# Causal-attention masks, row extremes and reciprocals of the feed-forward block on other engines

### What is the reference?

```python
def _causal_attention(nx, Wqkv, bqkv, Wo, bo):
    ...
    scores = jnp.einsum('bqhd,bkhd->bhqk', q, k) / jnp.sqrt(jnp.float32(HEAD_DIM))
    causal = jnp.tril(jnp.ones((S, S), bool))
    scores = jnp.where(causal, scores, jnp.finfo(scores.dtype).min)
    attn = jax.nn.softmax(scores, axis=-1)
    out = jnp.einsum('bhqk,bkhd->bqhd', attn, v).reshape(B, S, D)
    return out @ Wo + bo
```

### What does the change do?

PE no longer writes the masks. DVE adds them: one instruction for each head reads the scores in PSUM, multiplies by -1, combines with the mask (taken from SBUF, f32), writes back in place and reduces to a row extreme, and signals for each head. ACT takes the exponential with a scale of -1 and waits for each head. POOL raises the sums to the power -1 (128x4 for each group) and copies them to 8 columns a head, in place of DVE's reciprocals. The copy of the transposed probabilities of group 0, pair 1, goes from DVE to ACT, and PE's outputs of group 2 go ahead of the transposition of the reciprocals.

```diff
@@ -46,6 +46,7 @@
 FT = FF // P
 EPS = 1e-5
 MASKED = -1e30
+FAR = 3e38
 CLIP_LO, CLIP_HI = float(np.exp(np.float32(-11.0))), float(np.exp(np.float32(11.0)))
 
 
@@ -185,6 +186,7 @@
     fpT = arena_x[:, 2048:4096].rearrange("p (b j n) -> p b j n", b=2, j=8)
     fmx, fden = sb("fmx", [P, 2, 4]), sb("fden", [P, FG, 4])
     frd = sb("frd", [P, 4, FG, FD])
+    frc, minus = sb("frc", [P, FG, 4]), sb("minus", [P, 4])
     foT, frT = sb("foT", [P, P]), sb("frT", [P, P])
 
     gate_w = sb("gate_w", [P, E])
@@ -271,7 +273,7 @@
                               ALU.subtract, ALU.mult).then_inc(done, 1)
 
 
-    p_warm, p_mask, p_idle, p_half = sems("p_warm p_mask p_idle p_half")
+    p_warm, p_mask, p_idle, p_half, p_minus, g_rc = sems("p_warm p_mask p_idle p_half p_minus g_rc")
     a_W, a_wv, a_V, a_vsb = sems("a_W a_wv a_V a_vsb")
     a_qk, a_rot, a_sum, a_S, a_max, a_exp, a_rden, a_prob, a_PT, a_pT, a_PV = sems(
         "a_qk a_rot a_sum a_S a_max a_exp a_rden a_prob a_PT a_pT a_PV")
@@ -674,12 +676,9 @@
                 pe.wait_ge(f_std, stacked(g))
                 wait(pe, g_exp, 4 * (g - 1) + 2 * p + 2)
                 for hh in (2 * p, 2 * p + 1):
-                    pe.matmul(PS[:, SB + hh, 0:S], ident16[:], mask16[:, 0:2, :], start=True, stop=False,
-                              skip_group_check=True)
-                for hh in (2 * p, 2 * p + 1):
                     r = slice(32 * hh, 32 * hh + 32)
                     last = pe.matmul(PS[:, SB + hh, 0:S], f_st[r, g, 0:P], f_st[r, g, P:3 * P],
-                                     start=False, stop=True, skip_group_check=True)
+                                     start=True, stop=True, skip_group_check=True)
                 last.then_inc(g_S, 1)
 
             def group_probs(g, p):
@@ -729,10 +728,10 @@
             group_outputs(1)
             group_probs(3, 0)
             group_probs(3, 1)
+            group_outputs(2)
             pe.wait_ge(g_rd, FG)
             pe.matmul(PS[:, SB, 0:P], frd[:].rearrange("p h g d -> p (h g d)"), ident,
                       start=True, stop=True).then_inc(g_F, 1)
-            group_outputs(2)
             group_outputs(3)
             pe.wait_ge(f_std, FG)
             pe.wait_ge(m2_x2b, 1)
@@ -910,11 +909,11 @@
 
             def group_exp(g, p):
 
-                act.wait_ge(g_max, 2 * g + p + 1)
                 wait(act, g_PT, 2 * (g - 2) + p + 1 if g >= 2 else 0)
                 for hh in (2 * p, 2 * p + 1):
+                    act.wait_ge(g_max, 4 * g + hh + 1)
                     act.activation(fs[:, g % 2, hh, :], PS[:, SB + hh, 0:S], ACT.Exp,
-                                   bias=fmx[:, g % 2, hh:hh + 1], accum_out=fden[:, g, hh:hh + 1]).then_inc(g_exp, 1)
+                                   bias=fmx[:, g % 2, hh:hh + 1], scale=-1.0, accum_out=fden[:, g, hh:hh + 1]).then_inc(g_exp, 1)
 
             def group_copy(g, p):
 
@@ -930,6 +929,7 @@
             group_exp(1, 0)
             group_copy(0, 0)
             group_exp(1, 1)
+            group_copy(0, 1)
             group_copy(1, 0)
             group_exp(2, 0)
             group_exp(2, 1)
@@ -1080,15 +1080,11 @@
                 last.then_inc(f_std, 1)
 
             def group_max(g, p):
-                hs = slice(2 * p, 2 * p + 2)
                 dve.wait_ge(g_S, 2 * g + p + 1)
-                dve.tensor_reduce(fmx[:, g % 2, hs], PS[:, SB + 2 * p:SB + 2 * p + 2, 0:S], AX.X, ALU.max,
-                                  negate=True).then_inc(g_max, 1)
-
-            def group_factors(g):
-
-                dve.wait_ge(g_exp, 4 * g + 4)
-                dve.reciprocal(frd[:, :, g, :], fden[:, g, :].unsqueeze(2).to_broadcast([P, 4, FD])).then_inc(g_rd, 1)
+                for hh in (2 * p, 2 * p + 1):
+                    dve.tensor_tensor_reduce(PS[:, SB + hh, 0:S], PS[:, SB + hh, 0:S], const[:, C_MASK:C_MASK + S],
+                                             -1.0, FAR, ALU.add, ALU.min, fmx[:, g % 2, hh:hh + 1])\
+                       .then_inc(g_max, 1)
 
             def group_copy(g, p):
 
@@ -1112,19 +1108,14 @@
             group_max(0, 1)
             stack(3)
             group_max(1, 0)
-            group_factors(0)
             values()
             group_max(1, 1)
-            group_copy(0, 1)
             group_max(2, 0)
-            group_factors(1)
             group_max(2, 1)
             group_copy(1, 1)
             group_max(3, 0)
-            group_factors(2)
             group_max(3, 1)
             group_copy(2, 1)
-            group_factors(3)
             group_copy(3, 0)
             dve.wait_ge(g_frT, 1)
             dve.wait_ge(g_O, FG)
@@ -1202,6 +1193,7 @@
             pool.memset(idle[:], 0.0).then_inc(p_idle, 1)
             pool.memset(half[:], -0.5).then_inc(p_half, 1)
             pool.memset(euler[:], float(np.e))
+            pool.memset(minus[:], -1.0).then_inc(p_minus, 1)
             pool.memset(ones[:], 1.0).then_inc(x_ones, 1)
             pool.wait_ge(p_half, 1)
             ln_rstd(pool, ln_c)
@@ -1274,6 +1266,12 @@
 
             pool.wait_ge(ln_2.first, 1)
             pool.tensor_tensor(resid[:, 0, :], x2[:, 0, :], rows[:, 1, :], ALU.add).then_inc(m2_x2b, 1)
+            pool.wait_ge(p_minus, 1)
+            for g in range(FG):
+                pool.wait_ge(g_exp, 4 * g + 4)
+                pool.tensor_tensor(frc[:, g, :], fden[:, g, :], minus[:], ALU.pow).then_inc(g_rc, 1)
+                pool.wait_ge(g_rc, g + 1)
+                pool.tensor_copy(frd[:, :, g, :], frc[:, g, :].unsqueeze(2).to_broadcast([P, 4, FD])).then_inc(g_rd, 1)
             ln_rstd(pool, ln_3)
 
             pool.wait_ge(d_w, 1)
```

### Where does the old version spend its time?

The page is one execution under the profiler, slowest core; times in us unless marked ns, Lnnn a source line. Parts: engine busy times, 40 slices in busy tenths (PEclk is TensorE's granted clock), DMA queues, the critical chain, the costliest instruction groups (busy, mean ns, idle before and its releaser), DMA issues.

```text
span 138.5 us, 3059 instructions; the slowest of 8 cores (137.4 to 138.5 us)
## 1 busy us (share of the span) xinstructions
PE 126.6 (91%) x1172; PEld 91.1 (66%) x1172; DVE 85.6 (62%) x188; ACT 70.9 (51%) x177; POOL 75.5 (55%) x73
## 2 busy tenths in 40 slices
PE   6967989999999989999999999978989999999980
PEld 2436768997788766567657756644745565799970
DVE  0475898978867765428868867575299763343232
ACT  3042967564874448543552450400598875465640
POOL 2316564999999698899699599934100001110001
PEclk9999999999999999999999999999999999999998
DMA  4999999400000589960000000000000000000000
GB/s 115 171 268 268 311 310 304 156 5 2 0 0 5 121 259 316 290 233 2 5 2 5 0 5 0 0 5 0 0 0 0 5 5 0 5 0 0 0 0 19
DMA packets 5214, 11.04 MB, mean 80 GB/s; under 512 B 840, under 2 KB 2256, under 8 KB 5200
## 3 DMA queue, kind: packets, MB, share of 16 engines
q1 hardware_dynamic: 4768, 10.33, 25.2%
q10 hardware_dynamic: 432, 0.52, 1.6%
HBM read 10.79 MB, written 0.07 MB: 78 GB/s over the span
## 4 chain that ended last, share of the span: by engine, by line
PE 52%; issue 13%; DVE 12%; POOL 8%; ACT 6%; DMA 6%; SPq 2%; POOLq 0%; DVEq 0%; ACTq 0%
PE PS L573 7%; PE PS L616 7%; DMA arena_a<-in_pack 6%; PE PS L513 4%; DVE xrd L1040 4%; PE PS L629 3%; POOL kT L1199 3%; POOL kT L1197 3%; PE PS L481 3%; PE PS L470 2%; PE PS L461 2%; PE PS L503 2%; ACT f_hi L907 2%; DVE arena_x L1036 2%; ACT arena_x L916 2%
## 5 line engine op out<-in xcount | busy, mean ns | idle before, releaser
L886 ACT ACTIVATE arena_x<-PS 128x1024 f32<-128x1024 f32 x16 | 15.5, 1024 | 16.7 <-PE PS L573 16.7
L1036 DVE TENSOR_SCALAR arena_x<-arena_x 128x1024 f32<-128x1024 f32 x16 | 15.3, 979 | 10.6 <-ACT arena_x L886 10.6
L573 PE MATMUL PS<-qS,kT 32*128 32x256 f32 x256 | 16.1, 387 | 0.7 <-POOL kT L1199 0.3
L616 PE MATMUL PS<-arena_x,xv 128*32 128x256 f32 x256 | 15.4, 381 | 0.4 <-DVE arena_x L1036 0.4
L573 PEld LDWEIGHTS PS<-qS,kT 32*128 32x128 f32 x256 | 12.6, 184 | 4.2 <-issue 3.1
L115 PE MATMUL PS<-idle 128*128 128x512 bf16 x44 | 12.0, 415 | 1.3 <-POOL idle L1202 1.3
L1216 POOL TENSOR_TENSOR arena_a<-arena_a 128x512 f32<-128x512 f32 x8 | 10.2, 1277 | 5.2 <-DVE arena_a L999 5.2
L616 PEld LDWEIGHTS PS<-arena_x,xv 128*32 128x32 f32 x256 | 8.0, 110 | 6.6 <-DVE arena_x L1036 1.2
L1249 POOL TENSOR_TENSOR xs<-arena_x 128x512 f32<-128x512 f32 x8 | 11.3, 1432 | 0.6 <-DVE arena_x L1036 0.6
L954 ACT ACTIVATE k_t<-PS,arena_a 128x128 f32<-128x128 f32 x32 | 9.1, 365 | 5.0 <-PE PS L755 5.0
L1249 POOL TENSOR_TENSOR xs_b<-arena_x 128x512 f32<-128x512 f32 x6 | 9.7, 1631 | 3.5 <-DVE arena_x L1036 3.5
(11 more groups left out here) (177 smaller groups left out, 289.8 us busy)
## 6 DMA issues: line engine op xcount, KB each, us to landing
arena_a<-in_experts SPq DMA_DIRECT2D x8, 514.0 KB, 9.8
arena_a<-in_pack SPq DMA_DIRECT2D x2, 512.0 KB, 9.5
arena_x<-in_pack SPq DMA_DIRECT2D x4, 256.0 KB, 10.7
arena_a<-in_pack SPq DMA_DIRECT2D x3, 256.0 KB, 9.1
xwq<-in_pack SPq DMA_DIRECT2D x1, 512.0 KB
x_wo<-in_pack SPq DMA_DIRECT2D x1, 512.0 KB
f_wqk<-in_pack SPq DMA_DIRECT2D x1, 512.0 KB
ctx_tok<-in_pack ACTq DMA_DIRECT2D x1, 256.0 KB, 3.3
```

The lines of the kernel that those rows point to most:

```text
L573: last = pe.matmul(PS[:, SB + i, c * S:(c + 1) * S], kT[r, n, part, ks], qS[r, n % 2, part * S:(part + 1) * S], start=(part == 0), stop=(p ...
L616: last = pe.matmul(PS[32 * i:32 * i + 32, out_bank(n), part * S:(part + 1) * S], xv[:, 2 * j + c, 4 * n + i, part, :], xp[:, s % 2, i, c, ...
L886: act.activation(xp[:, s % 2, 2 * m:2 * m + 2, :, :].rearrange("p i c n -> p (i c n)"), PS[:, SB + 2 * m:SB + 2 * m + 2, :].rearrange("p a ...
L1036: dve.tensor_scalar(p, p, CLIP_LO, CLIP_HI, ALU.max, ALU.min).then_inc(x_clip, 1)
```

### What were the times without the change?

| | us |
|---|---|
| time, median of 3 runs | 140.25 (139.91 to 140.31) |
| the profiled execution's own time | 140.24 |
| its span, slowest core | 138.5 |
| PE busy | 126.6 |
| DVE busy | 85.6 |
| ACT busy | 70.9 |
| POOL busy | 75.5 |

### Faster or slower?

The kernel now needs 1.9% more time.

The changed kernel took 142.93 us in the median, against 140.20 us before in the same runs: a ratio of 1.0194, 95% interval 1.0182 to 1.0206. It is slower by 2.7 us. (One execution of six, at 158.88 us, is left out of the ratio; the others lie between 142.72 and 143.14 us.)

The account below looks back on a forecast made before the run. ACT's exponentials were taken to set the pace: -1.0 us of waits for maxima, +0.5 us for the added copy, sum -0.5 us. With a little held back for a slower VectorE instruction, 139.8 us, range 139.2 to 140.6.

Parts of the forecast that it names:

- The mask matmuls, 3.1 us of busy TensorE: Ahead of the scores in PE's order: removal saves nearly 0.4 us a pair, scores some 0.3 us sooner from group 2.
- ScalarE sets the pace: Where the change acts, ACT's exponentials, 102.33 to 113.03 us, set the pace; PE and DVE matter through late maxima.
- its waits for row extremes (1.0 us) would close: On ACT: sooner scores and an earlier first head from DVE close the waits for maxima, -1.0 us.
- The copy moved to ScalarE: One copy added on ACT, 585 ns, of which 0.5 stands on its path: +0.5 us.
- POOL's reciprocals: Last factors come 1.3 us after the last exponential, behind group 2's transposes and outputs, so nothing is added.
- The VectorE form: On DVE: nearest row 420 ns; a pair costs 0.1 to 0.2 us more, first head goes to ACT 0.27 us sooner.
- The way to a slower time: In-place PSUM form costs 600 ns or more a head, DVE becomes the limit, time about 141.5 us; slower overall: chance 0.18.
- the forecast gain of 0.5 us: Last exponential ends 0.5 us sooner and everything later, being serial, moves along: sum -0.5 us.

### Why was the prediction wrong?

It forecast 139.8 us, within 139.2 to 140.6, and the kernel took 142.93 us.

The main cause of the slower time is TensorE's clock. The mask matmuls were work that filled TensorE's idle time. Without them it was busy 3.35 of the 5 us from 99 to 104 us instead of 4.35 on the same core (core 4 of the profiled executions), and its longest idle stretch there grew from 0.65 to 1.06 us. The granted clock then fell from 1.00 to 0.50, that is from 2.4 to 1.2 GHz, and stayed there for 10 to 14 us on seven of the eight cores, through most of the attention. The stage, from the start of the queries' and keys' copies on ScalarE to the scaled output on VectorE, took 18.8 to 19.9 us on those cores, against 16.2 before. Taking only the mask matmuls out of the kernel before gave 142.81 us; putting them back into the changed one gave 140.75 us; filling its larger idle stretches with matmuls of zeros gave 140.12 us, with mean clocks of 0.994 to 1.000 on all cores, as before the change. The Trainium skill, "TensorE: Matmul & The Clock Gate", section "A second HAM failure mode: psum-queue depth-cycling", describes a kernel whose TensorE idles briefly between groups of matmuls often enough that its clock goes back and forth between half and full. The traces here agree in that idle stretches of 1.06 us and less were enough; they show one fall and one return in the stage, not a back and forth.

Point by point:

- The mask matmuls, 3.1 us of busy TensorE, were taken away and counted as a gain alone. This is the step that failed. At full clock taking them away is indeed a gain: 16.90 us of stage with them, 16.30 us without, in changed kernels that differ besides only in the filling matmuls. But on a core that then falls to half clock the stage is 2.5 to 3.6 us longer than that. The profile of before showed a clock of 1.00 from 99 to 118 us, the timeline showed an idle stretch of 0.65 us just ahead of the place, and the kernel keeps idle matmuls elsewhere (line 115) in other idle times; all three were there to be read.
- That ScalarE sets the pace, and that its waits for row extremes (1.0 us) would close, so that with the added copy the last exponential comes 0.5 us sooner. At full clock (larger gaps filled) this was nearly so: it started 0.4 us sooner in the stage (13.05 us in, where it was 13.45), though the waits did not close: 0.35 us for extremes and 0.22 us for transposes are left. At half clock, as the changed kernel ran, it started 1.3 us later (14.76 us in), with 1.0 us of waits for extremes and 1.0 us for transposes.
- The copy moved to ScalarE, at +0.5 us. Its size was right, 0.53 us of stage by putting it back on VectorE alone, but the way was another: it costs less as 0.58 us of ScalarE than as a wait of TensorE, whose outputs of group 0, and with them the next pair's scores, stand behind it.
- That POOL's reciprocals, with the transposition of the factors behind the outputs of group 2, add nothing. Wrong by 0.47 us: the time from the last exponential to the scaled output was 3.25 us, and 2.78 us with VectorE's reciprocals and the old place of the transposition. The two were not run apart. The duration was nearly right (1.3 us forecast from the last exponential to the factors, 1.4 us measured). But the factors' transposition now stands between two runs of output matmuls. From start to start, TensorE waits about 0.1 us for POOL ahead of it, it takes 0.42 us there instead of 0.32, the outputs of groups 2 and 3 take about 0.6 us each where one run of 32 took 1.09 us, and the eight transposes ahead of them take 1.27 us instead of 1.17. So most of the 0.47 us is the order on TensorE and the smaller part the wait for POOL, as the timelines have it; no run shows it by itself.
- The VectorE form. Forecast near 420 ns with the first head ready sooner; measured 446 ns with 141 ns of accumulator read, at 0.34 to 0.39 us a head. The way to a slower time that was named, 600 ns or more a head, did not happen, so the measured slower time has nothing to do with it.

At full clock the terms can be added from the stage times: reciprocals +0.47, copy +0.53, masks off TensorE -0.60, each measured by one difference between two kernels. The whole is 16.30 against 16.21 us, +0.1, which leaves -0.3 us for the VectorE form. That form was not run by itself, and the sum takes it that the copy and the masks, which both act between the first and the last exponential, simply add. The device time at full clock was 0.9997 of before (0.9984 to 1.0009). So even without the clock the forecast gain of 0.5 us was not there: the 0.4 us won up to the last exponential was lost behind it, to the 0.47 us of the reciprocals and their place.

What stays open: how little filling would hold the clock, and what brings it back. With the one large stretch filled, seven of twelve executions still took 140.99 to 143.13 us, in the profiled one through a single core, which fell behind an idle 0.41 us that the other seven cores had too. And the kernel before now and then lost some clock too: in nine of 28 executions one core had a mean clock of 0.983, at 140.17 to 140.82 us; no trace shows where.

### What carries over to other kernels?

Before taking work off TensorE, add up its busy time in the stretches around it: work that fills its idle time may be what keeps its clock full, and then idle matmuls have to take its place, in the stretch where TensorE waits, in the same change. A moved instruction costs what stands behind it in order on every engine, not its duration on the new one: follow its consumer one step further. With eight cores the slowest counts, so look at the granted clock of each core, and at more than one execution: here one core of eight at a mean clock of 0.960 took an execution from 140.1 to 143.1 us.

### What did the runs show of the hardware?

- The clock fell although TensorE was not idle for longer than 1.07 us on any core in the stretch from 97 us to the fall. With the longest stretch filled it still fell on one core, behind an idle 0.41 us. The loss differs from core to core in one execution: some 3.4 us at half clock on core 0, about 14 us on core 4, with the same idle stretches ahead of it (0.41, 1.05 to 1.06 and 0.18 to 0.19 us).
- The clock came back with hardly a pause in TensorE's work at half clock: TensorE was busy 2.94 of the 3.00 us from 104 to 107 us on core 0, which then had its clock again, and all of the 12 us from 104 to 116 us on core 4, which had not; what decides between the two no run shows. Slower matmuls fill their own gaps, which hides the cause: after the fall the profile shows a PE that is busy without pause.
- Fourteen matmuls of zeros in bf16, 128x256, held the clock as well as the sixteen mask matmuls did (mean 0.994 to 1.000 and 0.992 to 1.000). The eight in the largest idle stretch did not hold up the scores behind them, which still waited 0.18 us for ScalarE.
- POOL's power of 128x4 takes 1.01 us and its copy of 128x32 0.21 us; VectorE's reciprocal of the same 128x32 took 0.34 us in the trace of before.
